# Low parts of four experts' gate/up weights by copy and accumulating DMA, and two more down halves in three products

## What was changed

For experts 5 to 8, ScalarE writes the negated high part (scale -1). SyncE then copies that part to gu_lo by a DMA within on-chip memory, and GpSimd issues a second DMA that adds the raw weight to gu_lo. VectorE no longer makes the low parts of these experts. To match the sign, TensorE takes negated copies of the inputs, which ScalarE makes (one for x2T, one for each of the four experts' inputs). The buffers gu_hi and gu_lo become rings of five experts. Halves 6 and 10 join SPLIT, so their down products are three fp32r products too.

```diff
-    SPLIT = [4, 5, 8, 9, 12, 13, 14, 15, 16]
+    SPLIT = [4, 5, 6, 8, 9, 10, 12, 13, 14, 15, 16]
+    BY_DMA = range(5, EX)
...
+        x2T_minus = sb("x2T_minus", [P, 2, N], F32R)
+        xs_minus = sb("xs_minus", [P, len(BY_DMA), N], F32R)
...
@@ block.sync, after all loads
+            for e in BY_DMA:
+                for m in range(2):
+                    sp.wait_ge(s_whi, split_of(e, m))
+                    sp.dma_start(gu_lo[:, e % NW, m, :].bitcast(F32), gu_hi[:, e % NW, m, :].bitcast(F32)).then_inc(s_copied[e - BY_DMA[0]][m], 16)
@@ block.gpsimd, at its end
+            for e in BY_DMA:
+                for m in range(2):
+                    pool.wait_ge(s_copied[e - BY_DMA[0]][m], 16)
+                    nc.gpsimd.dma_start(gu_lo[:, e % NW, m, :], gu_raw[:, e, m, :], accum_op=ALU.add).then_inc(s_added[e - BY_DMA[0]][m], 16)
@@ block.scalar
             def weight_high(e, m):
                 act.wait_ge(s_gu[e], 16)
-                nc.scalar.activation(gu_hi[:, e - 1, m, :], gu_raw[:, e, m, :], ACT.Copy).then_inc(s_whi, 1)
+                if e > NW:
+                    act.wait_ge(s_up, HALVES * (e - NW + 1))
+                sign = -1.0 if e in BY_DMA else 1.0
+                nc.scalar.activation(gu_hi[:, e % NW, m, :], gu_raw[:, e, m, :], ACT.Copy, scale=sign).then_inc(s_whi, 1)
...
+                if e in BY_DMA:
+                    nc.scalar.activation(xs_minus[:, e - BY_DMA[0], :], xs[:, e, :], ACT.Copy, scale=-1.0).then_inc(s_xsminus, 1)
...
+                if g == 3:
+                    act.wait_ge(s_x2lo, 1)
+                    nc.scalar.activation(x2T_minus[:, :, :], x2T_parts[:, :, :], ACT.Copy, scale=-1.0).then_inc(s_x2minus, 1)
@@ block.vector
-                if e + 2 < EX:
+                if e + 2 < EX and e + 2 not in BY_DMA:
                     weight_low(e + 2, half)
@@ block.tensor
+            def three_minus(ps, a_minus_hi, a_lo, b_hi, b_minus_hi, b_minus_lo):
+
+                nc.tensor.matmul(ps, a_minus_hi, b_minus_hi, start=True, stop=False)
+                nc.tensor.matmul(ps, a_lo, b_hi, start=False, stop=False)
+                return nc.tensor.matmul(ps, a_minus_hi, b_minus_lo, start=False, stop=True)
...
-                if half == 0:
+                if half == 0 and e in BY_DMA:
+                    pe.wait_ge(s_x2minus, 1)
+                    pe.wait_ge(s_added[e - BY_DMA[0]][0], 16)
+                elif half == 0:
                     pe.wait_ge(s_wlo, split_of(e, 0))
                 gate(g)
-                if half == 0:
+                if half == 0 and e in BY_DMA:
+                    pe.wait_ge(s_added[e - BY_DMA[0]][1], 16)
+                    pe.wait_ge(s_xsminus, e - BY_DMA[0] + 1)
+                    pe.wait_ge(s_xslo, e)
+                elif half == 0:
                     pe.wait_ge(s_wlo, split_of(e, 1))
                     pe.wait_ge(s_xslo, e)
                 up(g)
```

More of the change, by code:

```diff
@@ L45, in adapter_moe @@
     assert TAIL == 64 and B * E >= P - TAIL and TAIL + L <= P
-    NP, NH = 3, 4
+    NP, NH, NW = 3, 4, 5
     LAG = 2
     WARM, FILL, FILL_COPY = 16, 8, 4
-    SPLIT = [4, 5, 8, 9, 12, 13, 14, 15, 16]
+    SPLIT = [4, 5, 6, 8, 9, 10, 12, 13, 14, 15, 16]
+    BY_DMA = range(5, EX)
     SPLIT_DOWN = sorted({g // HALVES for g in SPLIT})
@@ L67, in adapter_moe @@
         dn_raw = sb("dn_raw", [P, EX, F])
-        gu_hi = sb("gu_hi", [P, EX - 1, 2, F], F32R)
-        gu_lo = sb("gu_lo", [P, EX - 1, 2, F], F32R)
+        gu_hi = sb("gu_hi", [P, NW, 2, F], F32R)
+        gu_lo = sb("gu_lo", [P, NW, 2, F], F32R)
         at = [0, N, N + LA, N + LA + B * E, N + LA + B * E + KA, N + LA + B * E + KA + B, small.shape[1]]
@@ L95, in adapter_moe @@
         x2T = sb("x2T", [P, N])
-        x2T_hi = sb("x2T_hi", [P, N], F32R)
-        x2T_lo = sb("x2T_lo", [P, N], F32R)
+        x2T_parts = sb("x2T_parts", [P, 2, N], F32R)
+        x2T_minus = sb("x2T_minus", [P, 2, N], F32R)
+        x2T_hi, x2T_lo = x2T_parts[:, 0, :], x2T_parts[:, 1, :]
         rest = sb("rest", [P, B])
@@ L166, in adapter_moe @@
         s_wlo = sem("s_wlo")
+        s_added = [[sem(f"s_added{e}_{m}") for m in range(2)] for e in BY_DMA]
+        s_copied = [[sem(f"s_copied{e}_{m}") for m in range(2)] for e in BY_DMA]
+        s_x2minus = sem("s_x2minus")
+        s_xsminus = sem("s_xsminus")
         s_dhi = sem("s_dhi")
@@ L292, in _ @@
             act.wait_ge(s_x2T, TT)
-            nc.scalar.activation(x2T_hi[:, :], x2T[:, :], ACT.Copy).then_inc(s_x2hi, 1)
+            nc.scalar.activation(x2T_hi, x2T[:, :], ACT.Copy).then_inc(s_x2hi, 1)
             input_high(1)
@@ L360, in input_low @@
                 dve.wait_ge(s_xshi, e)
-                nc.vector.tensor_tensor(xs_lo[:, e, :], xs[:, e, :], xs_hi[:, e, :].bitcast(F32), ALU.subtract).then_inc(s_xslo, 1)
+                raw, high = xs[:, e, :], xs_hi[:, e, :].bitcast(F32)
+                if e in BY_DMA:
+                    raw, high = high, raw
+                nc.vector.tensor_tensor(xs_lo[:, e, :], raw, high, ALU.subtract).then_inc(s_xslo, 1)
             def weight_low(e, m):
                 dve.wait_ge(s_whi, split_of(e, m))
-                nc.vector.tensor_tensor(gu_lo[:, e - 1, m, :], gu_raw[:, e, m, :], gu_hi[:, e - 1, m, :].bitcast(F32),
+                nc.vector.tensor_tensor(gu_lo[:, e % NW, m, :], gu_raw[:, e, m, :], gu_hi[:, e % NW, m, :].bitcast(F32),
                                         ALU.subtract).then_inc(s_wlo, 1)
@@ L398, in _ @@
             dve.wait_ge(s_x2hi, 1)
-            nc.vector.tensor_tensor(x2T_lo[:, :], x2T[:, :], x2T_hi[:, :].bitcast(F32), ALU.subtract).then_inc(s_x2lo, 1)
+            nc.vector.tensor_tensor(x2T_lo, x2T[:, :], x2T_hi.bitcast(F32), ALU.subtract).then_inc(s_x2lo, 1)
             weight_low(1, 1)
@@ L504, in gate @@
                         mm = nc.tensor.matmul(ps, gu_raw[:, e, 0, f], x2T[:, :], start=True, stop=True)
+                    elif e in BY_DMA:
+                        mm = three_minus(ps, gu_hi[:, e % NW, 0, f], gu_lo[:, e % NW, 0, f], x2T_hi, x2T_minus[:, 0, :],
+                                         x2T_minus[:, 1, :])
                     else:
-                        mm = three(ps, gu_hi[:, e - 1, 0, f], gu_lo[:, e - 1, 0, f], x2T_hi[:, :], x2T_lo[:, :])
+                        mm = three(ps, gu_hi[:, e % NW, 0, f], gu_lo[:, e % NW, 0, f], x2T_hi, x2T_lo)
                 mm.then_inc(s_gate, 1)
@@ L515, in up @@
                         mm = nc.tensor.matmul(ps, gu_raw[:, e, 1, f], xs[:, e, :], start=True, stop=True)
+                    elif e in BY_DMA:
+                        mm = three_minus(ps, gu_hi[:, e % NW, 1, f], gu_lo[:, e % NW, 1, f], xs_hi[:, e, :],
+                                         xs_minus[:, e - BY_DMA[0], :], xs_lo[:, e, :])
                     else:
-                        mm = three(ps, gu_hi[:, e - 1, 1, f], gu_lo[:, e - 1, 1, f], xs_hi[:, e, :], xs_lo[:, e, :])
+                        mm = three(ps, gu_hi[:, e % NW, 1, f], gu_lo[:, e % NW, 1, f], xs_hi[:, e, :], xs_lo[:, e, :])
                     if k == PAIR - 1 or g == G - 1:
```

## The program it belongs to

```python
# x: (64, 32, 128); one low-rank adapter with LayerNorm, chosen per batch row, then 8 experts and a shared one (F = 512)
x = x + adapter_layernorm(x, language_ids, W1, b1, W2, b2, gamma, beta)
h = x
g = einsum('bsd,edf->ebsf', h, Wg)
u = einsum('bsd,edf->ebsf', h, Wu)
expert_outs = einsum('ebsf,efd->ebsd', silu(g) * u, Wd)
expert_output = einsum('be,ebsd->bsd', gating_probs, expert_outs)
shared = einsum('bsf,fd->bsd', silu(h @ Sg) * (h @ Su), Sd)
x = x + (1 - sg) * expert_output + sg * shared          # all float32
```

## Where the time went without the edit

| what | value |
|---|---|
| time, median of 3 | 58.22 us (58.06 to 59.48) |
| the profiled execution | 58.09 us |
| its span, slowest core (4) | 56.6 us |
| spans of the 8 cores | 55.5 to 56.6 us |
| granted TensorE clock, all cores | 1.000 |
| TensorE matmul busy | 52.2 us, 92% |
| VectorE busy | 40.7 us, 72% |
| ScalarE busy | 32.7 us, 58% |
| GpSimd busy | 2.7 us, 5% |
| chain of waits that ended last | 86% TensorE, 7% DMA |

### Its profile

One profiled execution on the slowest core, in us unless ns is written; L12 is line 12 of the kernel. 1 busy time (PEld: TensorE's weight loads), 2 busy tenths in 40 slices (PEclk: granted clock), 3 DMA queues, 4 the chain that ended last, 5 costly groups with the idle time before them and its releaser, 6 DMA issues.

```text
span 56.6 us, 1261 instructions; the slowest of 8 cores (55.5 to 56.6 us)
## 1 busy us (share of the span) xinstructions
PE 52.2 (92%) x367; PEld 47.7 (84%) x367; DVE 40.7 (72%) x87; ACT 32.7 (58%) x64; POOL 2.7 (5%) x12
## 2 busy tenths in 40 slices
PE   2998999999999999999999999999999999999900
PEld 2664799967899999999999999999999999997700
DVE  0204464679548998899899699899699999299130
ACT  0073081645874695675986855987939957734000
POOL 3720000400000000000000000000000000000000
PEclk9999999999999999999999999999999999999999
DMA  0499799998798999999400000000000000000002
GB/s 0 47 294 293 180 327 307 287 356 264 240 214 323 409 361 327 290 367 316 184 29 12 0 0 0 0 0 0 0 0 0 0 0 12 0 6 0 0 0 93
DMA packets 3050, 7.83 MB, mean 138 GB/s; under 512 B 346, under 2 KB 612, under 8 KB 3044
## 3 DMA queue, kind: packets, MB, share of 16 engines
q1 hardware_dynamic: 3024, 7.74, 45.7%
q10 hardware_dynamic: 20, 0.01, 0.1%
HBM read 7.62 MB, written 0.13 MB: 137 GB/s over the span
## 4 chain that ended last, share of the span: by engine, by line
PE 86%; DMA 7%; issue 1%; DVE 1%; DVEq 0%
PE down_ps L541 14%; PE gate_ps L494 7%; PE gate_ps L495 7%; PE gate_ps L496 7%; DMA small_in<-in_small 7%; PE up_ps L494 6%; PE up_ps L496 6%; PE up_ps L495 6%; PE down_ps L494 4%; PE down_ps L496 4%; PE down_ps L495 4%; PE gate_ps L504 3%; PE gate_ps L443 3%; PE up_ps L515 3%; PE gate_ps L436 2%; PE gate_ps L469 1%
## 5 line engine op out<-in xcount | busy, mean ns | idle before, releaser
L260 ACT ACTIVATE silu<-gate_ps 128x512 f32<-128x512 f32 x18 | 10.8, 598 | 9.0 <-PE gate_ps L496 8.6
L369 DVE TENSOR_TENSOR h<-up_ps,silu 128x512 f32<-128x512 f32 (+1 forms) x18 | 12.1, 673 | 4.5 <-ACT silu L260 2.9
L365 DVE TENSOR_TENSOR gu_lo<-gu_raw,gu_hi 128x512 fp32r<-128x512 f32 x16 | 10.9, 686 | 0.0
L494 PE MATMUL gate_ps<-x2T_hi,gu_hi 128*128 128x256 f32 x32 | 10.7, 334 | 0.0
L264 ACT ACTIVATE gu_hi<-gu_raw 128x512 fp32r<-128x512 f32 x16 | 9.8, 622 | 0.0
L541 PE MATMUL down_ps<-h,dn_raw 128*128 128x256 f32 x36 | 9.2, 379 | 0.0
L495 PE MATMUL gate_ps<-x2T_hi,gu_lo 128*128 128x256 f32 x32 | 9.0, 280 | 0.0
L496 PE MATMUL gate_ps<-x2T_lo,gu_hi 128*128 128x256 f32 x32 | 8.9, 279 | 0.0
L496 PE MATMUL up_ps<-xs_lo,gu_hi 128*128 128x256 f32 x31 | 8.7, 281 | 0.0
L494 PE MATMUL up_ps<-xs_hi,gu_hi 128*128 128x256 f32 x31 | 8.7, 281 | 0.0
L495 PE MATMUL up_ps<-xs_hi,gu_lo 128*128 128x256 f32 x31 | 8.7, 279 | 0.0
(11 more groups left out here) (92 smaller groups left out, 77.5 us busy)
## 6 DMA issues: line engine op xcount, KB each, us to landing
gu_raw<-in_gate_up SPq DMA_DIRECT2D x9, 512.0 KB, 12.7
dn_raw<-in_down SPq DMA_DIRECT2D x9, 256.0 KB, 14.6
small_in<-in_small SPq DMA_DIRECT2D x1, 329.5 KB, 3.7
w_in<-in_w SPq DMA_DIRECT2D x1, 192.0 KB, 4.0
outT<-result SPq DMA_DIRECT2D x1, 128.0 KB, 1.8
tables_in<-in_tables ACTq DMA_DIRECT2D x1, 10.0 KB
```

The lines of the kernel that those rows point to most:

```text
L260: nc.scalar.activation(silu[:, g % NP, :], gate_ps[g % NP][:, :], ACT.Silu).then_inc(s_silu, 1)
L365: nc.vector.tensor_tensor(gu_lo[:, e - 1, m, :], gu_raw[:, e, m, :], gu_hi[:, e - 1, m, :].bitcast(F32), ALU.subtract).then_inc(s_wlo, 1)
L369: nc.vector.tensor_tensor(h[:, g % NH, cols], up_bank(g, k)[:, cols], silu[:, g % NP, cols], ALU.mult).then_inc(s_h, 1)
L494: nc.tensor.matmul(ps, a_hi, b_hi, start=first, stop=False)
```

## On the chip

Run time went up by 17.2%.

The changed kernel takes 68.06 us (median of 4 runs, 67.75 to 68.41) against 58.16 us before: ratio 1.172, 95% interval 1.167 to 1.176. It is 9.9 us slower, beyond the range of the forecast. Times in this document are medians of all executions, and a ratio leaves out those in which a core or a die ran slow, so the two can differ a little. The profiled execution took 68.12 us; its longest span, core 2's, is 66.3 us against 56.6 before.

What follows compares the result with a forecast made beforehand. TensorE was taken to bound the kernel; waits of 4.3 us less a gain of 0.3 made 4 us of loss. The forecast was put a little lower, at 61.5 us, range 57.9 to 64.0.

Steps and rivals of the forecast that it cites:

- The latency: High part to low part, experts 5 to 8: copy 2.2 to 2.4 us, accumulating DMA about 3, together 5.4 us.
- the store of 128 KB: Called the only small transfer in the trace; its 1.8 us to land was the basis for estimating the 256 KB DMAs.
- The slack: High part's end to up product: 4.2 us for experts 5 and 8, 4.2 to 4.7 for experts 6 and 7.
- a late up product moves the next expert's high part: Experts 5 to 8: silu and next high part move too, so each expert pays: 1.2 + 0.7 + 1.2 + 1.2 = 4.3 us.
- The gate weights: Gate weights of the experts made by DMA: about 6 us of slack, said to just fit.
- The gain of 0.3 us: Two down halves on TensorE go from 0.86 us of plain float32 to some 0.71: 0.16 us each, 0.3 together.
- VectorE's relief: VectorE loses eight low parts but is off the chain of waits, so this is worth nothing by itself.

## Afterwards

### Why the prediction was wrong

The forecast was 61.5 us, slower by 3.3; the change was slower by 9.9. The direction held, and so did the mechanism, that TensorE waits for as long as the DMAs' latency exceeds the slack, the time from the high part to the first use of the low part. The size of the latency did not, nor that of the slack, and the clock was left out.

**The main cause.** For experts 5 to 8 a low weight part, made before by one VectorE operation of 0.68 us, now takes a copy by DMA, a hand-over to GpSimd, an accumulating DMA and a hand-over to TensorE. On the slowest core of the changed kernel, core 2, TensorE started 8.8 us late in five waits for it, and lost 1.5 us more at a lower clock behind the last. With the same 16 DMAs writing a tile nobody reads, and VectorE making the low parts, the kernel took 58.59 us, though the DMAs took no less time (2.2 to 5.4 us each): the traffic costs at most 0.5 us, and the rest comes with the waiting. With one of the two DMAs replaced by a VectorE copy it took 60.21 us.

**The latency, the step that failed.** From high part to low part the prediction put 5.4 us: 2.2 to 2.4 for the copy and about 3 for the accumulating DMA. Measured from the end of the high part to TensorE's start, it was 6.6 us for expert 5's gate weights and 7.4, 9.2, 7.4 and 8.1 us for the up weights of experts 5 to 8. Three things were short. The two hand-overs (0.5 us before GpSimd's DMA, 0.35 before TensorE) were left out. The accumulating DMA takes 3.3 to 3.7 us even with no copies by DMA in the kernel, and GpSimd spends 0.86 us of this on issuing. And the estimate took each transfer as if alone. The first copy, with no accumulating DMA beside it, did land in 2.3 us, as estimated from the store of 128 KB, 1.8 us. But one that ran beside two accumulating DMAs took 5.0:

```profile
34.25 0.53 ACT gu_hi L283
34.84 4.98 DMA gu_lo<-gu_hi
39.85 0.49 issue
40.34 3.31 DMA gu_lo<-gu_raw
43.65 0.35 issue
44.00 0.36 PE up_ps L527
```

(Chain of the changed kernel, core 2, expert 6's up weights. The accumulating DMAs of the two parts before were issued at 33.60 and 36.06 and landed 4.2 and 4.9 us later.) The store was called the only small transfer in the trace. It was not: the page of the kernel before also has a load of 192 KB, from off-chip memory and with other loads in flight, which took over twice as long:

```profile
w_in<-in_w SPq DMA_DIRECT2D x1, 192.0 KB, 4.0
```

That row was a sign that a transfer beside others can take much longer. The Trainium skill, "DMA: Bandwidth & Descriptors", section "Anatomy of one DMA — SWDGE (gpsimd) path", puts a DMA issued by GpSimd at about 2.0 us plus its bytes at 436 GB/s, which makes an estimate of 2.6 us for 256 KB; the traces do not agree for the accumulating one, 3.3 us at the least from issue to landing. The same page, section "SWDGE vs HWDGE vs iDMA", says that hardware-made and software-made descriptors feed different queues inside each DMA engine, which serves them in turn; 2.3 us alone against 5.0 beside others agrees with that, though no run separates this cause from others.

**The slack** was put at 4.2 us for the up weights of experts 5, 7 and 8 and 4.7 for expert 6. On core 2 it was 5.0, 7.7, 5.6 and 5.9 for experts 5 to 8, because a wait falls between the high part and its use and so lengthens that slack. The claim that a late up product moves the next expert's high part by as much, so that each pays nearly the same loss, was too simple. This error hid part of the other. Over the four up products the latency was 10.6 us above the estimate and the slack 7.0 us above it, so the waits came to 7.9 us for 4.3 predicted. With 4.2 us of slack and the latencies measured the loss would have been about 15 us; that the forecast missed by no more is luck.

**The gate weights** were said to fit into a slack of about 6 us. Expert 5's did not: 6.6 us against 5.7, a wait of 0.9.

**The clock was not in the sum.** After some of these waits TensorE runs at 1.2 GHz, half its speed, for a few microseconds: 16 matmuls at 0.21 us in place of 0.12 on the slowest core, 1.5 us. With idle products filling the waits the clock stayed at 0.995 or above on all cores of the profiled execution and the kernel took 66.22 us, 1.8 us less than the change. So about 8.1 of the 9.9 us (7.1 to 9.0 by the interval of that run) are the waits themselves and about 1.8 the clock. The two do not simply add up: cores 1, 3 and 5 of the changed kernel lost the clock after expert 5's wait, and expert 6's weights had then arrived before TensorE came to them. When only expert 8 went by DMA, one wait of about 2 us came; four cores kept the clock and ended at 58.7 to 59.3 us, four lost it and ended at 60.8 to 62.5.

**The gain of 0.3 us and VectorE's relief** were each judged alone. The two down halves by themselves gave 58.28 us, ratio 1.005: each adds a low part of h to VectorE's order and TensorE waited about 0.4 us for it. That VectorE was off the chain before was true; without relief it did not stay off when given more work. In the changed kernel TensorE did not wait for these low parts on core 2. So VectorE's relief was worth something together with the split, but it was bought with the waits.

### What to carry to other kernels

Moving work from a busy engine to DMAs trades throughput for latency: before doing it, add up issue, landing, and hand-over of every transfer in the series, beside the other transfers then in flight, and compare the sum with the time from the producer to the first use. Where the sum is longer, cut a hop or start the chain earlier; with the copy made by VectorE in place of a DMA the loss here fell from 9.9 to about 2 us. With both DMAs kept and the high parts made up to two halves earlier the kernel took 62.29 us, a loss of about 4, since the copies then met the last weight loads and some cores lost the clock. On a kernel that TensorE bounds, price a wait by its own length and by the clock that can be lost behind it: here a single wait of about 2 us cost the cores that kept the clock 2.7 us, and the slowest core of each execution 1.3 to 3.2 us more than the slowest of those.

### What the hardware showed that was not expected

- A 256 KB copy within on-chip memory landed in 2.3 us with no accumulating DMA beside it, and in 2.2 to 5.0 us when one or two were in flight for some of that time (changed kernel, core 2). An accumulating DMA took 3.3 to 3.7 us in the kernel whose copies VectorE made, 3.3 to 4.9 us in the changed kernel, and up to 7.4 us on core 7 where the high parts were made earlier. Overlap does not explain each of them: the last accumulating DMA of core 2 had nothing beside it and took 3.8 us.
- With one expert by DMA, nearly the same wait, 2.1 and 1.9 us, left one core at a clock of 0.59 from 50 to 55 us and another at 1.00 in the same execution. The length alone does not tell: core 1 lost the clock after 1.98 us and core 5 kept it after 2.23. What does was not settled by these runs.
- On core 2 of the changed kernel the wait from 35.8 to 38.2 us left the clock at 1.00, and the one from 54.6 to 56.8 did not. What tells the two apart stays open as well.
